# Four fused layers: queries and keys stacked from SBUF to SBUF, one copy of the input, another order in the gated layer, and stores put off into the scan

## The chip, the cores and the metric

The program runs on one core of one Trainium2 chip, all four layers in one launch. The metric is the device time of one execution in microseconds, the median over several runs. In the profile PE is TensorE, PEld its weight loads, DVE VectorE, ACT ScalarE, POOL GpSimd and SP SyncE, whose queue issues nearly all transfers.

## The reference

Four images of 64 x 64 positions with 128 channels pass through four layers, all in float32.

```python
# layer 0: 7x7 neighbourhood attention, 4 heads of 32, gated, with a residual
qkv = (x @ qkv_w + qkv_b).reshape(B, H, W, 3, HEADS, HEAD_DIM)
scores = einsum('bxyhd,bxyklhd->bxyhkl', q, kwin) + bias[None]
attn = softmax(scores.reshape(B, H, W, HEADS, k * k), axis=-1)
out = einsum('bxyhkl,bxyklhd->bxyhd', attn, vwin).reshape(B, H, W, C)
gate = sigmoid(relu(x @ g1_w + g1_b) @ g2_w + g2_b)
x = (out @ proj_w + proj_b) * gate + x
# layer 1: group norm, full attention over the 4096 positions, residual (not touched by the change)
# layer 2: gated product and layer norm
left = x @ W_left + b_left + x @ W_eq + b_eq
right_sum = sum(x @ W_right + b_right, axis=2, keepdims=True)
out = (left * right_sum * sigmoid(x @ W_gate + b_gate)) @ W_out + b_out
x = layer_norm(out + x, ln_scale, ln_bias)
# layer 3: depthwise convolution with silu, then a selective scan in four directions, gate, norm, Wout
```

## The kernel before

The layers follow one another: layer 0 until about 705 us, layer 1 until 2808, layer 2 until 3009, the convolution of layer 3 until 3489, its scan until the end. Each layer is a stage in which every engine runs a list of instructions written out by hand, one function per engine (`sync` for SP, `tensor`, `scalar`, `vector`, `gpsimd`), and waits on semaphores. A queue never overtakes itself: what is written behind a waiting instruction waits with it.

**Layer 0.** The 32 blocks `G` are eight image rows each, 512 positions. A block has four steps `n`, each a patch of 8 x 16 positions. A step computes for each head scores against a window of 14 x 22 keys (`score`, L350), a softmax on VectorE and ScalarE, transposes (L367), and the product with the gathered values (`attend`, L382). float32 products of queries and keys are made from two halves: `hl` holds for q and for k the rounded value and the remainder, and `qs` and `ks` hold them stacked three deep along 96 partitions, so that one matmul of 96 rows forms the three partial products. Beside its scores each step does one job for the block after next (`jobs`, L132): step 0 the k projection, step 1 q, step 2 v, step 3 `hide` (the hidden layer of the gate). `xn` and `xq` hold a block of the input in natural order and in the order of the patches; q and hide read the second.

The way of q and k into their stacks goes through DRAM. When ScalarE and VectorE have split a projection (L418, L461), SP stores both halves to the DRAM tensor `hls` (`part_out`, L200), and one step later waits for that store to land and loads three copies back (`stack`, L211 for q, L217 for k), each 32 partitions wide. Values go to DRAM too (`keep_v`, L222, into `vs`), and `bring` (L231) gathers three pieces of a patch's window for each step, one step ahead, with five buffers; it waits until `vs` of the neighbouring blocks has landed. `bias` (L193) loads one ninth of the position biases, 616 KB; three come at step 2 and three at step 12. `fetch` (L186, L190) loads the input two blocks ahead. In the loop of SP a step is: stacks of the step before, biases, the store or fetch of this step's job, then `bring(n + 1)`.

**Layer 2.** Chunks `g` of 512 positions, 32 in all, go through a pipeline: `front` turns a chunk (PE L1175, copied by ACT L1234), `rows` sums it (DVE L1303), `sum_` multiplies the sums with W_right (PE L1182, DVE L1300), `chunk` makes gate and left products (PE L1189, L1193; ACT L1253 the sigmoid; DVE L1289, L1294 the products), `tail` multiplies by W_out (PE L1201) and adds the input and takes the moments (DVE L1277 to L1283), every fourth chunk four square roots are taken together, ACT L1246 normalises, `turn` (PE L1210) turns the chunk back. At the start SP issues 13 weights and then the input.

**Convolution and scan.** `store_turned` (L1479) writes the transposed convolution output of an image to DRAM `ub`, two transfers of 2 MB; the last image's are the last thing that SP issues there. The scan's SP list starts with four loads of u from `ub`, then constants (L1805 to L1810), z (L1798), and then the steps `T`. VectorE's scan step is L1955 and L1968; after the third it reads wo (L1972).

Of the kernel before, what the change touches and what calls it, by code (L numbers as in the profile page):

```python
# [6 lines left out]
F32 = mybir.dt.float32  # L7
# [67 lines left out]
def layer0(nc, io, vs, hls, x1):  # L75
    with ExitStack() as ctx:
# [18 lines left out]
        xq = P.sb("xq", [128, 2, 512])  # L95
# [16 lines left out]
        kimg = ks[:].rearrange("p a (h w) -> p a h w", w=HW)  # L112
# [3 lines left out]
        xn_in, xq_in, split_out = P.slots("xn_in", 2), P.slots("xq_in", 2), [P.slots(f"split_out_{x}", 2) for x in "qk"]  # L116
        k_in, q_in, v_out = P.slots("k_in", 4), P.slots("q_in", 3), P.slots("v_out", 4)
# [59 lines left out]
        def sync(e):  # L177
            w = Waits(e)

            def fetch(G):  # L180
                b, rb = divmod(G, 8)
                s, sl = G % 2, slice(512 * rb, 512 * rb + 512)
                if G >= 2:
                    full(w, ("k", G - 2))
                    full(w, ("v", G - 2))
                e.dma_start(xn[:, s, :], io["xT"][b, :, sl]).then_inc(xn_in[s], 16)  # L186
                if G >= 2:
                    full(w, ("q", G - 2))
                    full(w, ("hide", G - 2))
                e.dma_start(xq[:, s, :], io["xqT"][b, :, sl]).then_inc(xq_in[s], 16)  # L190
# [4 lines left out]
            def part_out(what, G):  # L195
                u = 0 if what == "q" else 1
                emptied(w, (what, G))
                if G >= 4:
                    w.wait_ge(*((q_in[(G - 4) % 3], 48 * ((G - 4) // 3 + 1)) if u == 0 else (k_in[G % 4], 48 * (G // 4))))
                e.dma_start(hls[2 * (G % 4) + u].rearrange("s c n -> c s n"), f32(hl[:, G % 2, u])).then_inc(split_out[u][G % 2], 16)  # L200

            def stack(what, G):
                b, rb = divmod(G, 8)
                u = 0 if what == "q" else 1
                slot = hls[2 * (G % 4) + u]
                w.wait_ge(split_out[u][G % 2], 16 * (G // 2 + 1))
                if u == 0:
                    if G >= 3:
                        w.wait_ge(S_full, 16 * (G - 3) + 16)
                    for k, j in enumerate((0, 1, 0)):  # L210
                        e.dma_start(f32(qs[32 * k:32 * k + 32, G % 3]), slot[j].rearrange("(h p) n -> p h n", h=4)).then_inc(q_in[G % 3], 16)  # L211
                else:
                    last = min(G - 7, 8 * b - 1)
                    if last >= 0:
                        w.wait_ge(S_full, 16 * last + 16)
                    for k, j in enumerate((0, 0, 1)):
                        e.dma_start(f32(ks[32 * k:32 * k + 32, :, 512 * rb:512 * rb + 512]), slot[j].rearrange("(h p) n -> p h n", h=4)).then_inc(k_in[G % 4], 16)  # L217
# [23 lines left out]
            for job in (("q", 0), ("k", 0), ("k", 1)):  # L241
                part_out(*job)
            bias(0)
            for job in (("q", 0), ("k", 0), ("k", 1)):
# [6 lines left out]
            bring(0)  # L251
            stack("q", 1)
            fetch(2)
            fetch(3)
            for n in range(N + 6):
                for what, G in jobs(n - 1) if n else ():
                    if what in ("q", "k"):
                        stack(what, G)
# [6 lines left out]
                for what, G in jobs(n):  # L265
                    if what in ("q", "k"):
# [41 lines left out]
        def tensor(e):  # L308
            w = Waits(e)

            def project(what, G):
# [7 lines left out]
                if what in ("q", "k"):  # L319
                    X, ready, c0 = (xq, xq_in[s], 0) if what == "q" else (xn, xn_in[s], 128)  # L320
                    w.wait_ge(ready, 16 * (G // 2 + 1))
                    w.wait_ge(prepared, 3)
                    e.matmul(bank, wqkv[:, c0:c0 + 128], X[:, s, :], start=True, stop=True).then_inc(done, 1)
# [6 lines left out]
                elif what == "hide":  # L330
                    w.wait_ge(xq_in[s], 16 * (G // 2 + 1))
                    w.wait_ge(weights, 128)
                    e.matmul(bank[0:64, :], g1w[:], xq[:, s, :], start=True, stop=True).then_inc(done, 1)
# [6 lines left out]
            def score(n, h):  # L340
# [9 lines left out]
                e.matmul(psS[:, u % 3, 0:308], qs[:, G % 3, h, 128 * i4:128 * i4 + 128], kimg[:, h, kr:kr + 14, kc:kc + 22],  # L350
# [58 lines left out]
        def scalar(e):  # L409
            w = Waits(e)  # L410

            def project(what, G):
                if what in ("q", "k"):
                    t = 0 if what == "q" else 1
                    full(w, (what, G))
                    if G >= 2:
                        w.wait_ge(split_out[t][G % 2], 16 * (G // 2))
# [667 lines left out]
def layer2(nc, io, x2, x3t, K, V):  # L1085
    with ExitStack() as ctx:
# [25 lines left out]
        weights, conv_weights, x_in, out = P.sem("weights"), P.sem("conv_weights"), [P.slots(f"x_in{s}_", 2) for s in range(3)], P.slots("out", 2)  # L1112

        X_full, G_full, A_full, R_full, O_full = (P.sem(n) for n in ("X_full", "G_full", "A_full", "R_full", "O_full"))

        X_free, gated, rooted, normed, A_exped = P.sem("X_free"), P.sem("gated"), P.sem("rooted"), P.sem("normed"), P.sem("A_exped")
# [13 lines left out]
        def sync(e):  # L1130
            w = Waits(e)
            for dst, src in ((ident[:], io["ident"]), (wts[:, 0, :], io["L2_conv_W_left"]), (wts[:, 1, :], io["L2_conv_W_eq"]),
# [6 lines left out]
            def fetch(b):  # L1139
                for hf in range(2):  # L1140
# [23 lines left out]
        def tensor(e):  # L1164
            w = Waits(e)

            def front(g):
                b, ch = divmod(g, 8)
                u = X_use["front", g]
                w.wait_ge(x_in[b % 3][ch // 4], 16 * (b // 3 + 1))  # L1170
                w.wait_ge(weights, 208)
# [6 lines left out]
            def sum_(g):  # L1178
                w.wait_ge(rows, g + 1)
                if g:  # L1180
# [32 lines left out]
            for g in range(N + 11):  # L1213
# [4 lines left out]
                if 0 <= g - 3 < N:  # L1218
                    tail(g - 3)
                if 0 <= g - 2 < N:  # L1220
                    chunk(g - 2)
                if 0 <= g - 9 < N:
                    turn(g - 9)

        def scalar(e):
            w = Waits(e)
            w.wait_ge(prepared, 3)
            for g in range(N + 11):
                if g < N:
# [4 lines left out]
                    e.activation(xt[:, g % 3, :], psX[:, u % 2, :], ACT.Copy).then_inc(X_free, 1)  # L1234
                if 0 <= g - 4 < N and (g - 4) % 4 == 3:
# [12 lines left out]
                if 0 <= g - 2 < N:  # L1248
                    m = g - 2
                    w.wait_ge(G_full, m + 1)  # L1250
                    if m >= 2:
                        w.wait_ge(left, m - 1)
                    e.activation(ee[:, m % 2, :], psG[:], ACT.Sigmoid, bias=cols[:, 3:4]).then_inc(gated, 1)  # L1253
# [7 lines left out]
            w.wait_ge(conv_weights, 208)  # L1261
            e.activation(cA, cA, ACT.Exp).then_inc(A_exped, 1)

        def vector(e):
            w = Waits(e)
            w.wait_ge(weights, 208)
# [29 lines left out]
            for g in range(N + 11):  # L1296
# [7 lines left out]
                if 0 <= g - 4 < N and (g - 4) % 4 == 3:  # L1304
                    q = (g - 4) // 4
                    r = rstd[:, q % 3]
                    w.wait_ge(rooted, q + 1)
# [826 lines left out]
```

## Time and profile before

| what | us |
|---|---|
| median of 3 runs | 4264.14 (4262.52 to 4265.78) |
| the profiled execution | 4262.88 |
| its span in the trace | 4261.1 |
| TensorE busy | 3945.6 (93%) |
| VectorE busy | 3165.6 (74%) |
| ScalarE busy | 2748.0 (64%) |
| GpSimd busy | 1220.4 (29%) |

The busy shares are means over stages with different limits; a stage is read from its own stretch. Rows of the timeline give the start of an instruction, its duration, engine, line, what it writes and reads, how many were put together in the row, and in brackets the idle time in front of it with what ended it. For SP the duration of a transfer is that of its issue; when the data are there is a separate figure, the time to landing.

### The profile page before, as it was taken

The page shows a single profiled execution, that of the slowest core. Times are in us where ns is not written, and L with a number is a line of the kernel's source. Part 1 is how long each engine was busy: PE and PEld are TensorE (multiplying, and loading weights), DVE is VectorE, ACT ScalarE, POOL GpSimd, SP SyncE. Part 2 cuts the span into 40 slices and gives each one's busy share as a digit, 9 for nine tenths or more (in the row PEclk, how much of TensorE's full clock was granted, in tenths as well). Part 3 has the DMA queues.
Part 4 walks back from the last instruction along what each step waited for, and adds up shares of the span by engine and source line. Part 5 has one row for each costly group of instructions (what it writes and reads, how often), then busy time and mean ns, then how long its engine had stood idle before and what let it go on. Part 6 is the DMA issues. An engine that isn't in the chain of part 4 may idle for free. (4 is left out here: it accounts for less than half of the span.)

```text
span 4261.1 us, 73543 instructions
## 1 busy us (share of the span) xinstructions
PE 3945.6 (93%) x25466; PEld 3030.1 (71%) x25466; DVE 3165.6 (74%) x7667; ACT 2748.0 (64%) x6175; POOL 1220.4 (29%) x1284
## 2 busy tenths in 40 slices
PE   6999997999999999999999999967799977889899
PEld 4777776799888998889988999955566642333247
DVE  4777776677787777877777777758466659887775
ACT  4677776677776777767777666647443447776643
POOL 2444443100010000100002000024124448886753
PEclk8999998999999999999999999989899986887789
DMA  8878783000010000100001000032233344554446
GB/s 230 230 224 231 223 222 106 12 23 21 18 39 26 19 26 13 48 19 25 19 21 42 9 11 9 11 89 72 88 140 128 118 164 141 174 167 154 146 158 208
DMA packets 301022, 407.80 MB, mean 96 GB/s; under 512 B 36970, under 2 KB 165994, under 8 KB 299626
## 3 DMA queue, kind: packets, MB, share of 16 engines
q1 hardware_dynamic: 286778, 385.76, 29.6%
q0 software_dynamic: 12288, 16.92, 1.4%
q8 instruction: 204, 3.34, 0.3%
q14 instruction: 168, 1.38, 0.1%
q10 hardware_dynamic: 1584, 0.40, 0.0%
HBM read 251.52 MB, written 148.90 MB: 94 GB/s over the span
## 5 line engine op out<-in xcount | busy, mean ns | idle before, releaser
L931 ACT ACTIVATE l_ph<-l_T 128x512 fp32r<-128x512 f32 x1024 | 611.8, 597 | 548.9 <-PE l_T L836 548.9
L1048 DVE TENSOR_TENSOR l_pl<-l_T,l_ph 128x512 fp32r<-128x512 f32 x1024 | 707.2, 691 | 275.0 <-ACT l_ph L931 274.1
L1037 DVE CUSTOM_DVE_ANT_0 l_pr<-l_S,l_zero 128x512 f32<-128x512 f32 x1024 | 704.6, 689 | 74.9 <-PE l_S L759 11.6
L936 ACT ACTIVATE l_pr<-l_pr,l_st 128x512 f32<-128x512 f32 x1024 | 731.7, 715 | 1.1 <-DVE l_st L1043 1.0
L848 PE MATMUL l_O<-l_ph,l_vh 128*128 128x256 f32 x2048 | 661.7, 323 | 12.2 <-DVE l_pl L1048 11.9
L836 PE MATMUL l_T<-l_ident,l_pr 128*128 128x128 f32 x4096 | 612.9, 272 | 0.0
L836 PEld LDWEIGHTS l_T<-l_ident,l_pr 128*128 128x128 f32 x4096 | 507.9, 140 | 136.4 <-issue 0.2
L849 PE MATMUL l_O<-l_ph,l_vl 128*128 128x256 f32 x2048 | 577.9, 282 | 0.0
L850 PE MATMUL l_O<-l_pl,l_vh 128*128 128x256 f32 x2048 | 576.5, 282 | 0.0
L1080 POOL TENSOR_TENSOR l_xs<-l_xs,l_bob 128x128 f32<-128x128 f32 x128 | 57.4, 460 | 1643.4 <-DMA l_xs<-x 1642.3
L757 PE MATMUL l_S<-l_kh,l_qh 128*128 128x512 f32 x1024 | 417.4, 408 | 0.3 <-DVE l_kl L997 0.2
L848 PEld LDWEIGHTS l_O<-l_ph,l_vh 128*128 128x128 f32 x2048 | 388.8, 190 | 27.9 <-DVE l_pl L1048 24.1
L758 PE MATMUL l_S<-l_kh,l_ql 128*128 128x512 f32 x1024 | 406.8, 397 | 0.0
L759 PE MATMUL l_S<-l_kl,l_qh 128*128 128x512 f32 x1024 | 404.4, 395 | 0.0
L849 PEld LDWEIGHTS l_O<-l_ph,l_vl 128*128 128x128 f32 x2048 | 388.8, 190 | 0.0
L850 PEld LDWEIGHTS l_O<-l_pl,l_vh 128*128 128x128 f32 x2048 | 385.9, 188 | 0.0
L2017 POOL TENSOR_TENSOR l3b_du<-l3b_dt,l3b_u 128x512 f32<-128x512 f32 x256 | 328.2, 1285 | 164.6 <-DVE l3b_du L1955 130.7
L489 DVE CUSTOM_DVE_ANT_0 l_pr<-l_S,l_bm 128x308 f32<-128x308 f32 x512 | 238.5, 467 | 147.6 <-PE l_S L350 145.6
L1955 DVE TENSOR_TENSOR_SCAN l3b_du<-l3b_L,l3b_du 128x512 f32<-128x512 f32 x256 | 324.4, 1267 | 24.3 <-POOL l3b_du L2017 21.1
L1860 PE MATMUL l3b_C<-l_D,l3b_selwide 128*128 128x512 f32 x238 | 235.7, 991 | 68.8 <-DVE l_planes L1968 35.2
L439 ACT ACTIVATE l_pr<-l_pr,l_st 128x308 f32<-128x308 f32 x512 | 278.9, 548 | 10.5 <-DVE l_st L493 9.6
L367 PE MATMUL l_T<-l_ident,l_pr 128*110 128x128 f32 (+1 forms) x1536 | 274.1, 290 | 0.1
(259 smaller groups left out, 8175.2 us busy)
## 6 DMA issues: line engine op xcount, KB each, us to landing
l3b_u<-ub SPq DMA_DIRECT2D x128, 512.0 KB, 3.9
hls<-l_hl SPq DMA_DIRECT2D x64, 512.0 KB, 5.2
l_qs<-hls SPq DMA_DIRECT2D x96, 256.0 KB, 4.1
l_ks<-hls SPq DMA_DIRECT2D x96, 256.0 KB, 4.4
zs<-l_tmp SPq DMA_DIRECT2D x64, 256.0 KB, 2.2
ub<-l3a_u SPq DMA_DIRECT2D x32, 512.0 KB, 3.0
ub<-l_planes SPq DMA_DIRECT2D x8, 2048.0 KB, 10.4
l3b_z<-zs SPq DMA_DIRECT2D x64, 256.0 KB, 3.6
```

What stands on the lines that cost most here:

```text
L757: e.matmul(out, lh, rh, start=True, stop=False)
L758: e.matmul(out, ll, rh, start=False, stop=False)
L759: return e.matmul(out, lh, rl, start=False, stop=True)
L836: t = e.transpose(psT[:, i, 256 * k + 128 * q:256 * k + 128 * q + 128], pr[:, (2 * g + q) % 5, 128 * kt:128 * kt + 128], ident[:])
L848: e.matmul(out, vh[:, kt, :], ph[:, i, ks], start=(j == 0 and k == 0), stop=False)
L849: e.matmul(out, vl[:, kt, :], ph[:, i, ks], start=False, stop=False)
L850: t = e.matmul(out, vh[:, kt, :], pl[:, i, ks], start=False, stop=(j == 15 and k == 1))
L931: e.activation(ph[:, i, :], psT[:, i, :], ACT.Copy).then_inc(p_hi, 1)
L936: e.activation(pr[:, s, es], pr[:, s, es], ACT.Exp, bias=st[:, s, 9:10], scale=SC, accum_out=st[:, s, 10 + k:11 + k]).then_inc(exped, 1)
L1037: e.tensor_tensor_reduce(pr[:, s, ks], psS[:, bk, :], zero[:].broadcast_to([128, 512]), 1.0, -3.0e38, ALU.add, ALU.max, st[:, s, kc:kc + 1 ...
L1048: e.tensor_tensor(pl[:, i, :], psT[:, i, :], f32(ph[:, i, :]), ALU.subtract).then_inc(p_lo, 1)
L2017: e.tensor_tensor(tU[:, m % 3, :], tT[:, m % (2 * B), :], u, ALU.mult).then_inc(dued, 1)
```

## The change

In layer 0 the patch-ordered copy of the input and `xq` go; q and hide read `xn` through a view that puts its columns in patch order (`blocks`). `hls` goes; `qs` and `ks` become one tile `kq`, with three slots of q and eight of k, and twelve transfers from SBUF to SBUF per block put the halves of q and of k there, two columns of 512 for each partition in one transfer. `stack` is called once a block, at the q job, and the scores wait for one semaphore. `bring(n + 1)` comes first in a step. At the start `fetch(2)` follows directly on the first two stacks.

In layer 2 the identity matrix and the first half image, in four pieces, come ahead of the other weights; VectorE's order in an iteration becomes sums, rows, chunk, tail, then the work on the square root; TensorE's tail comes last, and ScalarE's sigmoid ahead of the normalisation. The exponential and the sign of cA move from layer 2 to ScalarE in the scan, between the first softplus batch and the first exponentials. The last image's `store_turned` leaves the convolution; the scan issues it as eight pieces of 512 KB at steps T = 1, 4, ..., 22, and the first three z loads move to steps 26 to 28.

```diff
-        ks = P.sb("ks", [96, 4, TOK], F32R)
-        qs = P.sb("qs", [96, 3, 4, 512], F32R)
+        kq = P.sb("kq", [96, 4, 11, 512], F32R)
...
+        def blocks(t):
+
+            return t.rearrange("p (r i c) -> p i r c", r=8, i=4)
...
-            def part_out(what, G):
...
-                e.dma_start(hls[2 * (G % 4) + u].rearrange("s c n -> c s n"), f32(hl[:, G % 2, u])).then_inc(split_out[u][G % 2], 16)
-
-            def stack(what, G):
...
-                w.wait_ge(split_out[u][G % 2], 16 * (G // 2 + 1))
...
+            def stack(G):
+
+                for what in ("q", "k"):
+                    emptied(w, (what, G))
+                if G >= 3:
+                    w.wait_ge(S_full, 16 * (G - 3) + 16)
+                halves = hl[:, G % 2].rearrange("p u j n -> p (u j) n")
+                q_at, k_at = G % 3, 3 + G % 8
+                for h in range(4):
+                    hs = slice(32 * h, 32 * h + 32)
+                    for k, which in enumerate((slice(0, 3, 2), slice(1, 3), slice(0, 4, 3))):
+                        e.dma_start(f32(kq[32 * k:32 * k + 32, h, q_at:k_at + 1:k_at - q_at, :]), f32(halves[hs, which, :])).then_inc(kq_in[G % 4], 16)
...
             bias(0)
-            for job in (("q", 0), ("k", 0), ("k", 1)):
-                stack(*job)
-            part_out("q", 1)
+            stack(0)
+            stack(1)
+            fetch(2)
             keep_v(0)
             keep_v(1)
+            fetch(3)
             bias(1)
+            bring(0)
             bias(2)
...
             for n in range(N + 6):
...
+                if n + 1 < N:
+                    bring(n + 1)
...
                 for what, G in jobs(n):
-                    if what in ("q", "k"):
-                        part_out(what, G)
+                    if what == "q":
+                        stack(G)
...
-                if n + 1 < N:
-                    bring(n + 1)
...
+                        e.matmul(bank, wqkv[:, 0:128], blocks(xn[:, s, :]), start=True, stop=True).then_inc(done, 1)
...
                 for x in near(G):
-                    w.wait_ge(k_in[x % 4], 48 * (x // 4 + 1))
-                w.wait_ge(q_in[G % 3], 48 * (G // 3 + 1))
...
+                    w.wait_ge(kq_in[x % 4], 192 * (x // 4 + 1))
...
+            e.dma_start(ident[:], io["ident"]).then_inc(ident_in, 16)
+            for k in range(4):
+                e.dma_start(x[:, 0, 4 * k:4 * k + 4, :], x2[0, 8 * k:8 * k + 8].rearrange("(t r) c d -> (r c) t d", r=2)).then_inc(x_first[k], 16)
...
-            store_turned(NI - 1)
...
+            def store_turned(i):
+
+                h, cs = i // 4, slice(1024 * (i % 4), 1024 * (i % 4) + 1024)
+                e.dma_start(ub[1, h, 3, :, cs], planes[:, 1, h, cs]).then_inc(K.turned_out[1], 16)
```

SP in the middle of layer 0, one block of four steps, in the kernel before; `l_hl` are the halves, `l_vg` the gathered values, `l_vst` the new values:

```order
L200 DMA hls<-l_hl 128x2x512
L231 DMA l_vg<-vs 110x1x128 x2
L231 DMA l_vg<-vs 88x1x128
L217 DMA l_ks<-hls 32x4x512 x3
L200 DMA hls<-l_hl 128x2x512
L231 DMA l_vg<-vs 110x1x128 x2
L231 DMA l_vg<-vs 88x1x128
L211 DMA l_qs<-hls 32x4x512 x3
L222 DMA vs<-l_vst 128x4x128
L231 DMA l_vg<-vs 110x1x128 x2
L231 DMA l_vg<-vs 88x1x128
L186 DMA l_xn<-in_xT 128x512
```

The same place after the change:

```order
L217 DMA l_vg<-vs 110x1x128 x2
L217 DMA l_vg<-vs 88x1x128
L203 DMA l_kq<-l_hl 32x2x512 x12
L217 DMA l_vg<-vs 110x1x128 x2
L217 DMA l_vg<-vs 88x1x128
L208 DMA vs<-l_vst 128x4x128
L217 DMA l_vg<-vs 110x1x128 x2
L217 DMA l_vg<-vs 88x1x128
L187 DMA l_xn<-in_xT 128x512
L217 DMA l_vg<-vs 110x1x128 x2
L217 DMA l_vg<-vs 88x1x128
```

Two stores and six loads in two places have become twelve transfers in one, and the gather that reads the new values now stands right behind their store.

VectorE in layer 2, one iteration before; `l_O` is the product of the tail, `l_ll` that of the chunk, `l_rs` the row sums:

```order
L1300 TENSOR_SCALAR l_rs<-l_R,l_cols 128x8
L1303 TENSOR_REDUCE l_rs<-l_xt 128x8
L1277 TENSOR_TENSOR l_planes<-l_O,l_planes 128x512
L1280 BN_STATS l_bn<-l_planes 128x6 x4
L1283 BN_AGGR l_mv<-l_bn 128x2 x4
L1289 SCALAR_TENSOR_TENSOR l_ll<-l_A,l_cols,l_rs 128x512
L1294 TENSOR_TENSOR l_ll<-l_ll,l_ee 128x512
```

and after:

```order
L1286 TENSOR_SCALAR l_rs<-l_R,l_cols 128x8
L1289 TENSOR_REDUCE l_rs<-l_xt 128x8
L1275 SCALAR_TENSOR_TENSOR l_ll<-l_A,l_cols,l_rs 128x512
L1280 TENSOR_TENSOR l_ll<-l_ll,l_ee 128x512
L1263 TENSOR_TENSOR l_planes<-l_O,l_planes 128x512
L1266 BN_STATS l_bn<-l_planes 128x6 x4
L1269 BN_AGGR l_mv<-l_bn 128x2 x4
```

The products of the chunk have moved ahead of the addition that reads `l_O`.

## Rows read from the trace of the kernel before

**Rows 1.** Busy time by stretch: PE, PEld, DVE, ACT, POOL; granted clock, DMA share, GB/s.

```profile
130.00:661.00 531.00, 508.69 (x5768) 399.85 (x5770) 410.79 (x1585) 386.18 (x1244) 242.20 (x414) 0.95 0.80 225
```

**Rows 2.** Timeline of TensorE: first scores of blocks 4, 14, 15 and 30.

```profile
130.18 0.60 PE L350 MATMUL l_S<-l_ks,l_qs 96*128 96x308 f32 x1 [6.77 <-issue]
...
334.05 0.72 PE L350 MATMUL l_S<-l_ks,l_qs 96*128 96x308 f32 x1
...
352.55 0.72 PE L350 MATMUL l_S<-l_ks,l_qs 96*128 96x308 f32 x1
...
661.21 0.42 PE L350 MATMUL l_S<-l_ks,l_qs 96*128 96x308 f32 x1
```

**Rows 3.** Waits of SP from 130 to 661: us in total, times, longest.

```profile
SPq L211 <- DMA hls<-l_hl: 66.9, 26, 3.6
SPq L217 <- DMA hls<-l_hl: 50.0, 26, 3.3
```

**Rows 4.** Timeline of SP in block 17.

```profile
403.24 0.41 SPq L200 DMA_DIRECT2D hls<-l_hl  x1
403.70 2.16 SPq L231 DMA_DIRECT2D l_vg<-vs  x3
408.40 1.97 SPq L217 DMA_DIRECT2D l_ks<-hls  x3
...
415.99 1.26 SPq L211 DMA_DIRECT2D l_qs<-hls  x3
417.29 0.43 SPq L222 DMA_DIRECT2D vs<-l_vst  x1
```

**Rows 5.** Landings: L211 from 415.5 to 418 us; issues by line, KB, us to landing.

```profile
L211 SPq DMA_DIRECT2D l_qs<-hls x3: 312/427/428, 416.0 to 416.8; - x3
...
DMA to landing us min/median/max: 3.0/3.8/4.3
...
vs<-l_vst SPq DMA_DIRECT2D x32, 256.0 KB, 4.7
...
zs<-l_tmp SPq DMA_DIRECT2D x64, 256.0 KB, 2.2
```

**Rows 6.** Timelines of TensorE and VectorE in block 17.

```profile
395.16 0.72 PE L350 MATMUL l_S<-l_ks,l_qs 96*128 96x308 f32 x1
...
400.03 1.12 PE L323 MATMUL l_P<-l_xq,l_wqkv 128*128 128x512 f32 x2
...
401.39 0.40 PE L350 MATMUL l_S<-l_ks,l_qs 96*128 96x308 f32 x1
...
402.96 0.74 DVE L461 SCALAR_TENSOR_TENSOR l_hl<-l_P,l_cols,l_hl 128x512 fp32r<-128x512 f32 x1
```

**Rows 7.** Timelines of VectorE, SP and TensorE at the start.

```profile
15.12 0.75 DVE L461 SCALAR_TENSOR_TENSOR l_hl<-l_F,l_cols,l_hl 128x512 fp32r<-128x512 f32 x1 [0.59 <-ACT l_hl L418]
...
37.70 0.37 SPq L186 DMA_DIRECT2D l_xn<-in_xT  x1
...
42.95 2.04 PE L323 MATMUL l_P<-l_xn,l_wqkv 128*128 128x512 f32 x2 [20.82 <-DMA l_xn<-in_xT]
```

**Rows 8.** Timeline of SP in the convolution: a transfer from SBUF to SBUF, 28x512.

```profile
3103.51 0.77 SPq L1496 DMA_DIRECT2D l_D<-l3a_dm  x1
```

**Rows 9.** Layer 2: timelines of VectorE and TensorE at its start, and one group by line.

```profile
2817.75 0.29 DVE L1267 TENSOR_TENSOR l_wts<-l_wts 128x128 f32<-128x128 f32 x1 [11.40 <-DMA l_bob<-in_L_conv_b_out]
...
2822.05 1.12 PE L1175 MATMUL l_X<-l_ident,l_planes 128*128 128x128 f32 x4 [16.75 <-DMA l_planes<-x]
...
L1277 DVE TENSOR_TENSOR l_planes<-l_O,l_planes 128x512 f32<-128x512 f32 x32 | 22.1, 689 | 13.8 <-PE l_O L1201 13.8
```

**Rows 10.** Timelines of SP and VectorE at the start of the scan.

```profile
3486.57 0.83 SPq L1479 DMA_DIRECT2D ub<-l_planes  x2
...
3502.74 1.22 DVE L1955 TENSOR_TENSOR_SCAN l3b_du<-l3b_L,l3b_du 128x512 f32<-128x512 f32 x1 [8.63 <-POOL l3b_du L2017]
...
3511.74 0.48 DVE L1972 TENSOR_SCALAR l3b_gw<-l3b_wo,l3b_cg 128x128 f32<-128x128 f32 x2 [3.22 <-DMA l3b_wo<-in_L_conv_Wout]
```

More of the change, by code:

```diff
@@ L72, in col, with layer0 @@
     return v.rearrange("(p a) -> p a", a=1)
-def layer0(nc, io, vs, hls, x1):
+def layer0(nc, io, vs, x1):
     with ExitStack() as ctx:
@@ L183, in fetch @@
                 if G >= 2:
-                    full(w, ("k", G - 2))
-                    full(w, ("v", G - 2))
+                    for what in ("k", "q", "v", "hide"):
+                        full(w, (what, G - 2))
                 e.dma_start(xn[:, s, :], io["xT"][b, :, sl]).then_inc(xn_in[s], 16)
[L187 to L190, printed above, removed]
@@ L330, in project @@
                 elif what == "hide":
-                    w.wait_ge(xq_in[s], 16 * (G // 2 + 1))
+                    w.wait_ge(xn_in[s], 16 * (G // 2 + 1))
                     w.wait_ge(weights, 128)
-                    e.matmul(bank[0:64, :], g1w[:], xq[:, s, :], start=True, stop=True).then_inc(done, 1)
+                    e.matmul(bank[0:64, :], g1w[:], blocks(xn[:, s, :]), start=True, stop=True).then_inc(done, 1)
                 else:
@@ L1139, in fetch @@
             def fetch(b):
-                for hf in range(2):
+                for hf in range(0 if b else 1, 2):
                     if b >= 3:
@@ L1169, in front @@
                 u = X_use["front", g]
-                w.wait_ge(x_in[b % 3][ch // 4], 16 * (b // 3 + 1))
-                w.wait_ge(weights, 208)
+                if g < 4:
+                    w.wait_ge(x_first[g], 16)
+                else:
+                    w.wait_ge(x_in[b % 3][ch // 4], 16 * (b // 3 + (0 if b == 3 and ch < 4 else 1)))
+                w.wait_ge(ident_in, 16)
                 if u >= 2:
@@ L1179, in sum_ @@
                 w.wait_ge(rows, g + 1)
+                w.wait_ge(weights, 192)
                 if g:
@@ L1223, in tensor @@
                     turn(g - 9)
+                if 0 <= g - 3 < N:
+                    tail(g - 3)
         def scalar(e):
@@ L1234, in scalar @@
                     e.activation(xt[:, g % 3, :], psX[:, u % 2, :], ACT.Copy).then_inc(X_free, 1)
+                if 0 <= g - 2 < N:
+                    m = g - 2
+                    w.wait_ge(G_full, m + 1)
+                    if m >= 2:
+                        w.wait_ge(left, m - 1)
+                    e.activation(ee[:, m % 2, :], psG[:], ACT.Sigmoid, bias=cols[:, 3:4]).then_inc(gated, 1)
                 if 0 <= g - 4 < N and (g - 4) % 4 == 3:
@@ L1260, in scalar @@
                     e.activation(o3[:, m % 2, :], psX[:, u % 2, :], ACT.Identity, bias=cols[:, 5:6], scale=cols[:, 4:5]).then_inc(X_free, 1)
-            w.wait_ge(conv_weights, 208)
-            e.activation(cA, cA, ACT.Exp).then_inc(A_exped, 1)
         def vector(e):
             w = Waits(e)
-            w.wait_ge(weights, 208)
+            w.wait_ge(weights, 192)
             e.tensor_tensor(wts[:, 0, :], wts[:, 0, :], wts[:, 1, :], ALU.add).then_inc(prepared, 1)
@@ L1318, in vector @@
                         e.tensor_scalar(rstd[:, q % 3, 0, :], mv[:, q % 3, :, 1], 1.0e-5, None, ALU.add).then_inc(spread, 1)
-                if 0 <= g - 2 < N:
-                    chunk(g - 2)
+                if 0 <= g - 4 < N and (g - 4) % 4 == 3:
+                    q = (g - 4) // 4
+                    r = rstd[:, q % 3]
+                    w.wait_ge(rooted, q + 1)
+                    e.reciprocal(r[:, 2, :], r[:, 1, :]).then_inc(inv, 1)
+                    w.wait_ge(inv, q + 1)
+                    e.scalar_tensor_tensor(r[:, 3, :], mv[:, q % 3, :, 0], -1.0, r[:, 2, :], ALU.mult, ALU.mult).then_inc(shift, 1)
         def gpsimd(e):
             w = Waits(e)
-            w.wait_ge(weights, 208)
+            w.wait_ge(weights, 192)
             for g in range(N):
@@ L1810, in sync @@
                 e.dma_start(dst, src, allow_slow_non_contiguous=True).then_inc(weights, 16)
-            for j in range(3):
-                fetch(j)
             for T in times:
@@ L1815, in sync @@
                     load(T // 2 + 4)
+                i, late = divmod(T - 1, 3)
+                if 0 <= i < 8 and not late:
+                    store_turned(i)
+                if T in (26, 27, 28):
+                    fetch(T - 26)
                 if T - 1 in gates:
@@ L1919, in scalar @@
                     e.activation(tT[:, m % (2 * B), :], psd[:, use["d", m] % 2, :], ACT.Softplus).then_inc(soft, 1)
+                if b == 0:
+                    e.activation(cA, cA, ACT.Exp).then_inc(A_ready, 1)
+                    w.wait_ge(A_ready, 1)
+                    e.activation(cA, cA, ACT.Copy, scale=-1.0).then_inc(A_ready, 1)
+                    w.wait_ge(A_ready, 2)
                 for m in batch:
@@ L2107, in program @@
     yz = nc.dram_tensor("yz", [NI, 2, C, TOK], F32).ap()
-    layer0(nc, io, vs, hls, x1)
+    layer0(nc, io, vs, x1)
     layer1(nc, io, x1, x1t, x2)
```

78 lines of the change are left out of this document (17 added, 61 removed).

## Prediction

> **What bounds the kernel now.** I read the table by stretches first, then the chain of first scores on TensorE, then the waits of SP, then SP's own timeline, and last the starts of layers 2 and of the scan.
>
> In layer 0 TensorE looks like the bound: busy 508.69 of 531 us with the clock near full [rows 1]. The starts of blocks say otherwise. Blocks 4 to 29 take 661.21 - 130.18 = 531.03 us, 20.42 each; block 14, which nothing held up, takes 352.55 - 334.05 = 18.50 [rows 2]. So 1.9 us of a block are no work of TensorE. Block 4 even starts behind a gap of 6.77 us, while the profile names no releaser ("issue").
>
> The queue that everything goes through is SP's. Over those 26 blocks it waits 66.9 + 50.0 us for its own stores to `hls` to land, 4.5 us a block [rows 3]. A block of SP can be added up [rows 4]: 12 gathers of v, 2.16 for three, 8.6; two stores to `hls` 0.8; the six stacked loads 1.97 + 1.26 = 3.2; v, xn and xq at 0.43 1.3; the `hls` waits 4.5. That is 18.4. The 2.0 that are left of the period are the wait for v, longer gathers and small gaps. SP has nothing to spare, and TensorE waits for it.
>
> **Layer 0, the period.** What goes from SP's turn: two stores, their two waits, six loads, xq: 0.8 + 4.5 + 3.2 + 0.4 = 8.9 us. What comes: twelve transfers from SBUF to SBUF. The trace has none of this form. The stacked loads bound the issue at 0.42 (1.26 for three) and 0.66 (1.97 for three) [rows 4]; above that stands another SBUF to SBUF transfer, `l_D`, at 0.77, but of 28 partitions [rows 8], as the gathers of 110 and 88 partitions are dear at 0.72. Transfers of 32 or 128 partitions stand at 0.4, and the new ones have 32, so I take 0.45: 12 x 0.45 = 5.4. The wait for v moves: the gather that needs the new v now stands right behind its store, so all of the landing counts less the 0.43 of the issue. The landing is 4.7 beside this traffic and 2.2 for a store of the same size on a quiet queue [rows 5]; with a third of the bytes gone I take the middle, 3.0 of wait (1.8 to 4.3). SP's turn after: 8.6 + 5.4 + 0.9 (v, xn) + 1.0 of gaps + 3.0 = **18.9** us, from 17.3 (0.42 and 1.8) to 20.8 (0.5 and 4.3).
>
> Two other loops must be shorter. TensorE's own block is 18.50 [rows 2]. The loop through the new stack: the q job's halves are split 403.70 - 395.16 = 8.54 us into the block [rows 6], the twelve issues end at 13.9, and a stacked load lands within 4.3 of its issue [rows 5]: 18.2. It just fits, so SP's turn of 18.95 decides: 26 x (18.95 - 20.42) = **-38 us**. (The wait for a split that is late would hold the following gathers, which are four steps ahead, on SP.)
>
> The stack moves 1.5 MB a block in pieces of 32 partitions. Three loads of 256 KB issued from 416.0 to 416.8 land between 3.0 after the first and 4.3 after the last [rows 5], so two of them take 421.1 - 419.0 = 2.1 us, about 245 GB/s. The Trainium skill, page "SBUF — State Buffer", section "Door 1: The DMA port swizzle", has a 32-partition transfer reach half of the ports, at 189 to 218 GB/s; the trace's 245 does not agree. By the page the stack would need 8.3 us instead of 6.4, and with its 2 us of completion the loop above would be 18.8; then the floor rival below could not go under that (an estimate from the page: 4181 in place of 4172).
>
> **Layer 0, the start.** TensorE waits 20.82 us for xn of block 2, which SP issues at 37.70 and which lands at 42.95 [rows 7]: ahead of it stand the `hls` waits, six stacked loads, two bias loads and a gather. After the change the stacks of blocks 0 and 1 start when the first halves are split, two jobs ahead of the row at 15.12 and so about 12.5 [rows 7]; 24 x 0.45 = 10.8 us of issue follow, and the fetch comes at about 23.3. With 5.25 to landing that is 28.6, and 3.6 MB ahead of it at 225 GB/s [rows 1] reach to 28.5 from 12.5; I take 30.2: **-12.7**. Blocks 0 to 3 keep their 87 us (42.95 to 130.18); their two bias bursts of 1.8 MB stay. That may be too timid, since the stack now leaves ahead of the burst.
>
> **q and hide through a strided view.** Two jobs a block read eight rows of 16. A q job is two matmuls of 512 columns in 1.12 us, 1.1 ns a column; a score reads rows of 22 out of 64 and takes 0.40 for 308, 1.3 ns with its fixed part [rows 6]. I take nothing; the bounds are none and a doubling, 2 x 1.1 = 2.2 us of TensorE a block.
>
> **Layer 2.** Today x is issued behind 13 weight loads; TensorE waits until 2822.05, although VectorE has its weights at 2817.75 [rows 9]. Now x goes first in pieces, and the weights come last: with four more issues ahead of them, 4 x 0.45, they land about 2819.5. VectorE and ScalarE take up the first tile from there, not from 2822.05 plus the transposes: **-3** (0 to -4). In the loop VectorE waits 13.8 us over 26 times for TensorE's output product, which it asks for too early in its order [rows 9]. With `chunk` ahead of `tail` on VectorE and `tail` last on TensorE the product has an iteration's worth of other work before it is read. VectorE's other work stays, so I take most of that wait, **-12** (-15 to 0). The Exp of cA leaves the tail; it lay under the last store's landing, so nothing.
>
> **Scan start.** Two stores of 2 MB are issued at 3486.57 and the first u loads queue behind them: the first scan comes at 3502.74 after a wait of 8.63, and VectorE waits again for wo until 3511.74 [rows 10]. Without the 4 MB the queue is free; SP's list up to wo still ends near 3501.3 (its memset waits and 12 issues of 0.6), wo lands 2.2 later at 3503.5 [rows 5], and VectorE is at that point of its list at about 3503: **-8.7** (-5 to -10), with 0.6 of the cA work on ScalarE already in it. The eight pieces of 512 KB go out over 24 steps of 1.9 us: 4 MB in 45 us, 93 GB/s beside the loads; I count nothing.
>
> **Sum.** -38.2 - 12.7 - 15 - 8.7 = -74.6. The profiled execution took 4262.88 us with a span of 4261.1, the median is 4264.14; the sum on the first gives 4188.3, on the median 4189.5. **4189.**
>
> **Rivals.**
> 1. *The floor.* Issues at 0.42 and v landing in 2.2 bring SP's turn under 18.5, and TensorE runs block after block without a stop: 26 x 1.92 = 49.9, with -12.7, -18 and -10 together -90.6: 4172. For it: 32-partition loads at 0.42 [rows 4]; against it, the stack loop of 18.2 has 0.3 to spare.
> 2. *Dear issues, slower.* Twelve transfers at the 0.77 of `l_D` [rows 8] are 9.2; SP's turn is 22.7, and 26 x 2.3 = +60. With the other terms (-36.4) +24: 4287. It decides from a turn of 21.8, an issue of 0.69. For it: the only SBUF to SBUF row near in size; against it: 28 partitions.
> 3. *Strided reads cost.* At half of the bound, 1.1 us, TensorE's block is 19.6: 26 x 0.8 = -21 in place of -38, 4206.
> 4. *The waits only change place*: the v wait at 4.3 and issues at 0.5 give 20.8, +10 in place of -38; with -4 in layer 2 and -5 in the scan, 4251.
>
> **How the numbers follow.** The forecast (turns of 18.6 to 20.3) 0.48, the floor 0.22, strided 0.08, waits that change place 0.10, dear issues 0.12. Leaving out the dear issues and the extremes of the waits, the range is 4168 to 4252. A measurement tells some 0.2%, 8.5 us, from no change. Faster: 0.48 + 0.22 + 0.08 and half of the fourth, 0.83; same 0.05; slower 0.12.
>
> **What would show it.** In SP's timeline of after: twelve `l_kq` issues in 5.0 to 6.0 us a block, right or wrong for the main term; a wait of the gather for `vs` of about 3 us a block; block starts of TensorE 18.9 apart, with idle time before the first score of a block well under the 1.9 of today. Blocks of 18.5 would mean rival 1, q jobs above 1.12 us rival 3, issues near 0.77 rival 2. The first long wait of TensorE should end near 30; the wait for `l_O` in layer 2 nearly go; the first scan come some 5 us sooner after the convolution's end than now, and the read of wo 8.7 sooner. The prediction falls if the landing of the stack, not its issue, sets the start of a block.

## The result and the profile after

The changed kernel takes 4249.79 us (median of 12 runs) beside 4263.55 for the kernel before; the ratio is 0.9965, with a 95% interval of 0.9956 to 0.9974. That is 15 us or 0.35% faster, where 75 us were forecast. The time lies within the range, 2 us below its upper end (4252).

By layer, from the first instruction of one to the first of the next in the two profiled executions (spans 4261.1 and 4249.4 us):

| layer | before | after | difference | forecast |
|---|---|---|---|---|
| 0 | 704.8 | 727.3 | +22.5 | -50.9 |
| 1 | 2104.3 | 2103.8 | -0.5 | 0 |
| 2 | 200.1 | 172.2 | -27.9 | -15 |
| convolution | 480.0 | 481.0 | +1.0 | 0 |
| scan | 771.9 | 765.0 | -6.9 | -8.7 |

So the part from which most was expected lost time, and the rest gained more than it. In the timelines of TensorE and SP in layer 0 of the changed kernel:

```profile
30.11 2.04 PE L304 MATMUL l_P<-l_xn,l_wqkv 128*128 128x512 f32 x2 [9.40 <-DMA l_xn<-in_xT]
...
127.69 0.60 PE L330 MATMUL l_S<-l_kq 96*128 96x308 f32 x1 [9.06 <-DMA l_kq<-l_hl]
...
682.37 0.39 PE L330 MATMUL l_S<-l_kq 96*128 96x308 f32 x1 [1.15 <-DMA l_kq<-l_hl]
```

```profile
415.04 7.78 SPq L203 DMA_DIRECT2D l_kq<-l_hl  x12
422.86 2.23 SPq L217 DMA_DIRECT2D l_vg<-vs  x3
425.14 0.47 SPq L208 DMA_DIRECT2D vs<-l_vst  x1
427.99 2.47 SPq L217 DMA_DIRECT2D l_vg<-vs  x3
430.64 0.36 SPq L187 DMA_DIRECT2D l_xn<-in_xT  x1
431.06 4.62 SPq L217 DMA_DIRECT2D l_vg<-vs  x6
436.10 7.82 SPq L203 DMA_DIRECT2D l_kq<-l_hl  x12
```

The first long wait of TensorE ends at 30.11 in place of 42.95 [rows 7], as forecast. From block 4 to block 30 it is (682.37 - 127.69) / 26 = 21.33 us a block, 0.9 more than the 20.42 before [rows 2]. SP's turn from one stack to the next is 436.10 - 415.04 = 21.06: the twelve issues take 7.78, not 5.4, and 2.4 us pass between the end of the store of v and the gather behind it (425.61 to 427.99). Over all 24 blocks from 6 to 29 the twelve issues took 8.4 us on average, because one in most stacks takes 1.0 to 1.9 instead of 0.6.

What a block then waits for is the landing of its stack. The last of the twelve transfers issued from 436.10 lands at 446.64, and the first score that reads it follows at once:

```profile
446.78 0.39 PE L330 MATMUL l_S<-l_kq 96*128 96x308 f32 x1 [0.17 <-DMA l_kq<-l_hl]
```

In 22 of the 25 blocks from 5 to 29 the first score starts 0.14 us behind the last landing. The other three (7, 15 and 23) are the last of an image and need no keys of a next block.

SP's waits between 130 and 661 us (total, times, longest), and the table by stretches (PE, PEld, DVE, ACT, POOL; clock, DMA share, GB/s), which answers to [rows 1] and [rows 3]:

```profile
SPq L217 <- DMA vs<-l_vst: 53.2, 19, 4.3
SPq L203 <- DVE l_hl L441: 10.9, 10, 1.6
SPq L217 <- PE l_O L362: 8.9, 16, 1.1
SPq L63 <- DMA vs<-l_vst: 8.1, 3, 2.9
```

```profile
130.00:661.00 531.00, 494.65 (x5542) 387.42 (x5542) 395.65 (x1523) 372.65 (x1200) 233.57 (x400) 0.94 0.58 155
```

The 117 us of waits for `hls` are gone and the transfers move 155 GB/s in place of 225, but the time SP waits for v has grown from 20.7 to 53.2 us (a gather's second wait, which L63 holds, adds 3.2 before and 8.1 after), and its issues have taken the rest.

TensorE's stops cost more than their own length. In this stretch TensorE is idle for 531.00 - 494.65 = 36.4 us, 1.5 a block. Behind a long stop, such as the one that ends at 127.69, the granted clock is 0.50 (there until 133 us). Its mean in the stretch is 0.94, so that another 1.3 us a block are lost to the lower of the two clock levels, 1.2 GHz (an estimate, 0.06 of 21.3). Together they are about the 2.8 us by which a block is longer than the 18.5 of a free one [rows 2].

Layer 2 and the start of the scan after the change: the table by stretches, the group of the line that adds the tail's product, then the timelines of VectorE:

```profile
2860.00:2980.00 120.00, 107.30 (x591) 73.98 (x590) 117.59 (x385) 104.97 (x197) 64.16 (x41) 1.00 0.26 83
```

```profile
L1263 DVE TENSOR_TENSOR l_planes<-l_O,l_planes 128x512 f32<-128x512 f32 x32 | 21.8, 682 | 0.2 <-PE l_O L1189 0.2
```

```profile
3492.35 1.23 DVE L1951 TENSOR_TENSOR_SCAN l3b_du<-l3b_L,l3b_du 128x512 f32<-128x512 f32 x1 [2.99 <-POOL l3b_du L2013]
...
3498.51 0.67 DVE L1968 TENSOR_SCALAR l3b_gw<-l3b_wo,l3b_cg 128x128 f32<-128x128 f32 x2 [0.39 <-DMA l3b_wo<-in_L_conv_Wout]
```

VectorE is now busy 117.59 of 120 us in the middle of layer 2: it is the bound there, and its wait for the tail's product fell from 13.8 us [rows 9] to 0.2. In the scan, counted from the stage's first load (3484.42, before 3489.18), VectorE reads wo after 14.1 us in place of 22.6 [rows 10], 8.5 sooner.

### The profile page after: what moved, and what is told of

Read it like the earlier page. It is cut to its first block and busy times, and to the rows that moved or that the text cites. A ratio compares the mean times of both kernels' runs of the same rounds, so it can differ in the third digit from the quotient of the medians.

```text
span 4249.4 us, 73556 instructions
## 1 busy us (share of the span) xinstructions
PE 3954.3 (93%) x25466; PEld 3038.4 (72%) x25466; DVE 3166.3 (75%) x7667; ACT 2744.4 (65%) x6175; POOL 1219.7 (29%) x1283
## 5 line engine op out<-in xcount | busy, mean ns | idle before, releaser
L828 PEld LDWEIGHTS l_O<-l_ph,l_vh 128*128 128x128 f32 x2048 | 388.7, 190 | 27.9 <-DVE l_pl L1028 24.0
L330 PE MATMUL l_S<-l_kq 96*128 96x308 f32 x512 | 228.6, 448 | 54.7 <-DMA l_kq<-l_hl 52.5
```

Source lines behind the costliest of these rows:

```text
L828: e.matmul(out, vh[:, kt, :], ph[:, i, ks], start=(j == 0 and k == 0), stop=False)
```

## The experiments

Each kernel is compared by its ratio to the kernel before on the same chip; the changed kernel has 0.9965. One hundredth of a ratio is 43 us.

**Which part brings what.** Layer 0 of the kernel before, everything else as changed:

```diff
-    layer0(nc, io, vs, x1)
+    hls = nc.dram_tensor("hls", [8, 2, C, 512], F32).ap()
+    layer0(nc, io, vs, hls, x1)
...
```

> Layer 0 of the kernel before (queries and keys through DRAM, two input copies), all other parts as changed. Theory: the changed layer 0 loses 22.5 us by itself, and the other layers gain 34 in spite of it (layer 2 -27.9, scan -6.9, convolution +1, layer 1 -0.5): 4263.5 - 34 = 4229, 20 us under the changed kernel. Rival: the gains of layer 2 and the scan depend on when layer 0 ends or on what it leaves in the queues; then the time stays near 4250.

Measured: 4227.36 us, ratio 0.9904 (0.9887 to 0.9921), 26 us less than the changed kernel. Without the new layer 0 the change is worth more than with it.

**Issues or bytes.** Six transfers of 256 KB in place of twelve of 128 KB, and, apart from it, twelve transfers of half the columns:

```diff
+                for u, at in enumerate((q_at, k_at)):
+                    for k in range(3):
+                        hs = slice(32 * (k + u), 32 * (k + u) + 32)
+                        e.dma_start(f32(kq[32 * k:32 * k + 32, :, at, :]), f32(halves[hs])).then_inc(kq_in[G % 4], 16)
...
```

> The changed kernel with six transfers of 256 KB a block in place of twelve of 128 KB: the same bytes from SBUF to SBUF into the same places, half the issues; the halves that land are not the right ones, so layer 0 computes something else in the same time. Theory (issues, 0.64 us each, stand between the split and the first score): the stack takes 3.9 us of SP, the loop through TensorE falls from 20.5 to about 16, and the block period from 21.3 to 18.5-19.2: 55 to 73 us off, 4180 to 4195. Rival (bytes or their landing through 32 partitions set it): the period stays at 21 and the time within 10 us of 4250.

```diff
+                end = 512 if G < 8 else 256
...
+                        e.dma_start(f32(kq[32 * k:32 * k + 32, h, q_at:k_at + 1:k_at - q_at, 0:end]), f32(halves[hs, which, 0:end])).then_inc(kq_in[G % 4], 16)
```

> The changed kernel with twelve transfers a block that from block 8 on carry only the first 256 of 512 columns: half the bytes, as many issues; layer 0 computes with old columns. Theory of the issues: the period of the blocks stays near 21, at most the landing is some 0.5 us shorter; 4235 to 4250. Rival of the bytes: blocks 9 to 29 fall towards 18.5 and the time by 40 us or more.

Measured: 0.9917 (0.9897 to 0.9937) with six issues and 0.9921 (0.9901 to 0.9941) with half the bytes (two runs each), each about 20 us less than the changed kernel; blocks come every 20.5 us with six issues and every 20.8 (blocks 9 to 29) with half the bytes. Neither theory had that: each halving helps a little, none brings the block to 18.5. One stack of the changed kernel, one with six issues, and all of the stacks with half the bytes (issue duration least, median, most in ns, first and last start; then the time to landing):

```profile
L203 SPq DMA_DIRECT2D l_kq<-l_hl x12: 596/601/674, 436.1 to 443.3; - x12
...
DMA to landing us min/median/max: 2.5/3.2/3.6
```

```profile
L203 SPq DMA_DIRECT2D l_kq<-l_hl x6: 634/840/1321, 424.6 to 429.1; - x6
...
DMA to landing us min/median/max: 4.6/5.9/7.0
```

```profile
L204 SPq DMA_DIRECT2D l_kq<-l_hl x259: 587/597/1964, 199.9 to 640.3; - x130
```

An issue costs 0.60 for 128 KB and 0.60 for 64 KB: it does not go by the bytes. The issues of 256 KB cost 0.84 in the median. But the first two of this train took 0.67 and 0.63, as the first two of a train of twelve do (0.66 and 0.64 in the median), and the four behind them 0.84 to 1.32. So 0.84 is not the price of the form alone; what holds the later ones is not shown. Six issues save only 2.7 us of SP (a train of 5.7 in place of 8.4). And now the data are the slower train: the first lands at 424.6 + 4.6 = 429.2, the sixth at 429.1 + 7.0 = 436.1, five times 256 KB in 6.9 us or 190 GB/s. The Trainium skill, page "SBUF — State Buffer", section "Door 1: The DMA port swizzle", gives partitions 0 to 31 a rate of 189 GB/s for a transfer of 1 MiB and about 218 as the asymptote. The trace of this run agrees with that range: its stacks of blocks 6 to 29 run at 194 GB/s in the median (165 to 218). The prediction had set the figures aside because of 245 GB/s in loads from DRAM. That the ports are the cause here is not shown: the transfers of a stack go to three groups of 32 partitions, and no run changes that.

From the first issue to the last landing a stack takes 11.15 us in the changed kernel, 11.10 with six issues and 10.35 with half the bytes (means of blocks 6 to 29). Halving the issues leaves the data as the slower train, and halving the bytes leaves the issues, so neither shortens the stack by much. The store of v also lands later behind larger transfers (4.4 us in the median, against 3.2): SP's wait for it is 76.5 us with six issues, against 53.2.

**The two loops, one at a time.** Two waits come back each block: SP waits for the landing of v, and TensorE waits for the stack, which cannot start before q is split. One kernel moves every job one step ahead (k at step 3, q and the stack at step 0, v at 1), one moves all but v (the fetch then follows v, one step later), one moves v alone with its store:

```diff
-            G, i = n // 4 + 2, n % 4
+            G, i = (n + 1) // 4 + 2, (n + 1) % 4
...
-        before = [("q", 0), ("k", 0), ("k", 1), ("v", 0), ("q", 1), ("v", 1), ("hide", 0), ("open", 0), ("hide", 1), ("open", 1)]
+        before = [("q", 0), ("k", 0), ("k", 1), ("v", 0), ("q", 1), ("v", 1), ("hide", 0), ("open", 0), ("hide", 1), ("open", 1), ("k", 2)]
```

> The changed kernel with the jobs of layer 0 one step sooner (k of a block at step 3, q and with it the stack at step 0, v at 1, hide at 2), nothing else. Theory (the loop split - twelve issues - landing - first score is the bound): the loop has 4.5 us more, so it is no bound any more, and the gather has a step between the store of v and itself; SP's turn remains, 8.8 + 8.3 + 1.4 and at most 1.5 of wait, 18.5 to 20: period 19.5, 47 us off, about 4203 (4185 to 4223). Rival (SP's queue itself is full, or the transfers are slow): the period stays at 20.5 or more and the time above 4228.

```diff
+            G, i = (n + 1) // 4 + 2, (n + 1) % 4
+            return [(("k", "q", "hide", "v")[i], G)] if G < NB else []
...
```

> As the kernel with the jobs one step sooner, but with v left at step 2 and hide moved to step 1: the stack's loop has its 4.5 us more, and the gather still stands right behind the store of v. If the loop (split, twelve issues, landing) alone held the changed kernel, the blocks come at 18.5 and the time stays at 4170. If the wait for v on SP is a bound of its own (SP's turn 8.8 + 8.3 + 1.4 + 2 to 2.7 of wait = 20.5 to 21.2), the blocks come at 20.5 or more and the time lies between 4220 and 4242. Taken as likelier: the second, some 4228.

```diff
+            G, i = n // 4 + 2, n % 4
+            G += i == 3
+            return [(("k", "q", "hide", "v")[i], G)] if G < NB else []
...
+            keep_v(2)
             bias(1)
```

> The changed kernel with only the v job moved: v of the block after next is made and stored one block of steps ahead of the gather that reads it (v at step 3 for the next block, hide at step 2); k, q and the stack stay at steps 0 and 1. It is the other half of the pair with v left in place. SP's wait for v is gone, its turn is 18.5; the loop from the split (8.5 us into the block) over the stack (first issue to last landing 11.2 in the changed kernel) stays at 19.7 and, with steps at half clock behind each stop, 20 to 20.8. If both are bounds, the time is 4210 to 4235; if SP's turn alone was the bound, the blocks come at 18.5 and the time is 4165 to 4180.

| jobs that go sooner | ratio (interval) | us a block |
|---|---|---|
| none (the changed kernel) | 0.9965 (0.9956 to 0.9974) | 21.3 |
| k and q, with the stack | 0.9930 (0.9913 to 0.9946) | 21.2 |
| v | 0.9881 (0.9861 to 0.9900) | 20.5 |
| both | 0.9778 (0.9763 to 0.9792) | 18.6 |

With v left in place, SP waits from 130 to 650 us above all for v; the stack itself (L203) is held for only 2.2 us in all:

```profile
SPq L217 <- DMA vs<-l_vst: 52.1, 18, 3.4
...
SPq L217 <- PE l_O L364: 3.5, 7, 0.6
SPq L203 <- ACT l_gt L404: 2.2, 4, 0.7
```

SP is full: that is its turn, as the prediction drew it, with the stack at its real price. TensorE still waits for the landing there (29.4 us), because SP comes to the stack only 9.6 us into the block, although the split ends after 4.5. With v alone moved, SP waits for the others instead, and TensorE for the stack:

```profile
SPq L218 <- PE l_O L364: 33.1, 25, 5.2
SPq L204 <- DVE l_hl L443: 29.8, 24, 1.9
```

```profile
PE l_S L332 <- DMA l_kq<-l_hl: 20.7, 19, 2.0
```

That is the loop of split, stack and first score: the stack starts 9.3 us into the block, right behind the split, and its last landing is 11.3 us later (means of blocks 7 to 28), together 20.5, the period. With both moved (4169.78 us; blocks 4 and 30, SP's timeline, and the stretch):

```profile
117.30 0.60 PE L330 MATMUL l_S<-l_kq 96*128 96x308 f32 x1 [7.38 <-DMA l_kq<-l_hl]
...
600.42 0.42 PE L330 MATMUL l_S<-l_kq 96*128 96x308 f32 x1
```

```profile
403.11 8.47 SPq L203 DMA_DIRECT2D l_kq<-l_hl  x12
411.62 2.22 SPq L217 DMA_DIRECT2D l_vg<-vs  x3
413.89 0.47 SPq L208 DMA_DIRECT2D vs<-l_vst  x1
414.41 2.12 SPq L217 DMA_DIRECT2D l_vg<-vs  x3
...
421.53 8.78 SPq L203 DMA_DIRECT2D l_kq<-l_hl  x12
```

```profile
130.00:600.00 470.00, 470.00 (x5644) 369.44 (x5645) 401.15 (x1552) 379.26 (x1222) 238.08 (x407) 1.00 0.67 177
```

TensorE is busy all of the 470 us at full clock, and SP's turn is 421.53 - 403.11 = 18.42. The time is lower than expected (4185 to 4223) because the wait for v fell to 8.1 us in all, where up to 1.5 a block were allowed for. Each wait hid behind the other: removing one gives 0.2 or 0.8 us a block, removing both 2.7. This kernel is 80 us faster than the changed one by the ratios, and the fastest tried.

**Was the new path needed?** The same move in layer 0 of the kernel before, through DRAM:

```diff
-                for what, G in jobs(n - 1) if n else ():
+                for what, G in jobs(n - 1):
...
+            part_out("k", 2)
...
```

> Layer 0 of the kernel before (through DRAM) with its jobs one step sooner, all other parts as changed; beside the 4227 of the same without the move. Theory (before, SP's queue is full by itself: 18.4 of issues and hls waits and 2 more): the period stays near 20 and the time at 4210 to 4230. Rival (before, too, the loop through the landing was the bound, as in the changed kernel): the period falls to 18.5-19 and the time to 4175-4190; then the SBUF path was not needed for the gain.

Measured: 0.9903 (0.9888 to 0.9918), beside 0.9904 without the move. SP waits no less for its own stores when they leave sooner:

```profile
SPq L211 <- DMA hls<-l_hl: 68.1, 26, 5.8
SPq L217 <- DMA hls<-l_hl: 67.6, 25, 3.3
```

So the old path was bound by SP's queue, waits for its own stores included, and moving the jobs frees nothing there; the new path pays only with the jobs moved.

**The bias bursts.** Blocks 0 to 3 cost 127.69 - 31.16 = 96.5 us after the change, and 86.2 before it. In the changed kernel VectorE waits 6.26 us until 54.71 for the bias that SP issues from 49.18, behind the stack, and TensorE 9.06 until 127.69 (above). On top of the kernel with all jobs sooner, the loads were first put ahead of the loop, then singly behind the step's own transfers:

```diff
-                if n == 2:
-                    for k in range(3, 6):
-                        bias(k)
-                elif n == 12:
-                    for k in range(6, 9):
-                        bias(k)
+                if n in (9, 13, 17):
+                    bias((n + 15) // 4)
...
```

> The kernel with the jobs one step sooner, and the two bursts of three bias loads taken apart: 1 to 5 ahead of the loop, 6, 7 and 8 at steps 9, 13 and 17. Theory (the bursts of 1.8 MB hold the stack and the v of blocks 2 and 4): the gap of 7.4 us ahead of block 4 and its half-clock steps go, and the 1.5 of block 1: 10 us off, 4160. Rival: the first five loads now delay the first v and the first scores as much; no change, 4170.

```diff
+                if n in (0, 2, 3, 14, 18, 22):
+                    bias({0: 3, 2: 4, 3: 5, 14: 6, 18: 7, 22: 8}[n])
...
```

> The kernel with the jobs one step sooner, with one bias load at a time behind the step's own transfers: 3, 4, 5 at steps 0, 2, 3 and 6, 7, 8 at steps 14, 18, 22. Theory (a burst right ahead of the stack holds the block behind it): the gap of 7.4 us ahead of block 4 and 1.5 us in block 1 go with their half-clock steps, 8 to 10 us off 4170: ratio to the kernel before 0.9755 in place of 0.9778. Rival (SP's turn of 18.4 leaves no room, any load put in costs its time later): ratio 0.978 to 0.980.

Measured: 0.9788 (0.9774 to 0.9803) and 0.9780 (0.9763 to 0.9796), neither clear of 0.9778. In the second, blocks 0 to 3 do run free (34.91 to 108.09, 73.2 us in place of 82.8 with the bursts), but the time is lost again in later blocks:

```profile
108.09 0.55 PE L326 MATMUL l_S<-l_kq 96*128 96x308 f32 x1
...
129.35 0.39 PE L326 MATMUL l_S<-l_kq 96*128 96x308 f32 x1 [2.34 <-DMA l_kq<-l_hl]
```

A likely reason, argued and not shown: without the bias loads SP's issues and the gaps between them fill 18.0 us of a block of 18.5 (means of the kernel with all jobs sooner), which leaves a queue that fell behind little room to catch up. Why in the kernel with the bursts the blocks from 5 on stay undisturbed, and here not, was not found out.

**The order in layer 2.** VectorE's and TensorE's order put back, ScalarE's kept; and the reverse:

```diff
+                if 0 <= g - 3 < N:
+                    tail(g - 3)
                 if 0 <= g - 2 < N:
                     chunk(g - 2)
                 if 0 <= g - 9 < N:
                     turn(g - 9)
-                if 0 <= g - 3 < N:
-                    tail(g - 3)
```

> The changed kernel with the order of the iteration in layer 2 put back on VectorE and TensorE; the early input and the sigmoid ahead of the normalisation on ScalarE stay. Theory (the order on VectorE and TensorE brings the 25 us of the loop): layer 2 grows from 172 to 192-197 us, the time to 4270-4275. Rival (ScalarE's order brings half of it): layer 2 at 180-187, the time at 4258-4265.

```diff
-                    e.activation(ee[:, m % 2, :], psG[:], ACT.Sigmoid, bias=cols[:, 3:4]).then_inc(gated, 1)
                 if 0 <= g - 4 < N and (g - 4) % 4 == 3:
...
+                    e.activation(ee[:, m % 2, :], psG[:], ACT.Sigmoid, bias=cols[:, 3:4]).then_inc(gated, 1)
```

> The changed kernel with ScalarE's sigmoid in layer 2 put back behind the square root and the normalisation, the new order on VectorE and TensorE kept. VectorE now asks for the gate right after the row sums, so it would wait for four normalising instructions (1.65 us) in each iteration and for two table loads in every fourth: layer 2 grows from 172 to 200-225 us, the time by 30 to 50. Rival (ScalarE is early enough): below 4255.

Measured: 1.0109 (1.0094 to 1.0125) with a layer 2 of 234.6 us, 62 more than the changed kernel and 34 more than the kernel before; and 1.0040 (1.0025 to 1.0054) with 198.6 us. Waits in layer 2 of the first, and of the second:

```profile
ACT l_ee L1228 <- PE l_G L1177: 78.7, 31, 5.8
...
PE l_O L1189 <- DVE l_ll L1280: 56.1, 31, 5.0
```

```profile
DVE l_ll L1280 <- ACT l_ee L1241: 23.2, 17, 2.5
```

Neither order is worth anything without the other: a sigmoid that comes first on ScalarE waits for a product that TensorE forms only behind the tail, and a chunk that comes first on VectorE waits for a sigmoid behind the normalisation. Both expectations had the direction; the first was three times too small.

**The stores of the last image** and the z loads as before:

```diff
+            store_turned(NI - 1)
...
-                i, late = divmod(T - 1, 3)
-                if 0 <= i < 8 and not late:
-                    store_turned(i)
-                if T in (26, 27, 28):
-                    fetch(T - 26)
```

> The changed kernel with the last image's two stores of 2 MB put back at the end of the convolution and the three z loads ahead of the scan's loop; the work on cA stays in the scan. Theory (the stores held the first loads and wo): the first scan step comes 5 us later, wo 8, the scan takes 771 to 773 us in place of 765, the time +6 to +8. Rival (the gain of the scan came from the order of the z loads): no change within 2 us.

Measured: 0.9992 (0.9982 to 1.0002), 11 us more than the changed kernel. The scan takes 773.8 us, 8.8 more, the convolution 2.5 less, as expected together; VectorE waits for wo again:

```profile
3514.89 0.48 DVE L1966 TENSOR_SCALAR l3b_gw<-l3b_wo,l3b_cg 128x128 f32<-128x128 f32 x2 [3.49 <-DMA l3b_wo<-in_L_conv_Wout]
```

The rest is in layer 0, which is the same code in both: layer 1 starts at 736.3 here, and at 727.3, 732.9 and 735.0 in three other profiles of the same layer 0. The +22.5 of the first table comes from the shortest of these four.

## Why the prediction was wrong

- **What bounds the kernel before: right.** SP's queue, full with issues and waits for `hls`; moving the jobs changes nothing there (0.9903 beside 0.9904).
- **The term that failed: "Transfers of 32 or 128 partitions stand at 0.4, and the new ones have 32, so I take 0.45: 12 x 0.45 = 5.4".** An issue costs 0.60 and 0.04 to the next, and with the slow one in most stacks 8.4 us a block, 0.70 each. The prediction's own bound was 0.42 to 0.66, and its second rival turned at 0.69; it took the price from transfers to and from DRAM, although the one row of an SBUF to SBUF transfer stood at 0.77. Its sum for SP's turn with 8.4 in place of 5.4 is 21.9, and with the measured wait for v (2.35, not 3.0) 21.3. Measured between the stacks of blocks 6 and 29 are 21.28: issues 17.1 (gathers 8.3, the stack 7.9, v and xn 0.8), gaps 1.0, waits for v 2.35, for the split 0.5 and for the gather's buffers 0.35. Layer 0 missed by 73 us, 26 x (21.33 - 18.95) = 62 of it by the period, and 10 in blocks 0 to 3.
- **"It just fits": the loop through the stack** was put at 18.2 with 5.4 of issues, below the turn of SP. With the measured 11.2 from first issue to last landing it is 19.7, and with the split 9.2 us into the block instead of 8.5, 20.5: a second bound beside SP's turn, shown by moving v alone. The prediction had named the sign, "if the landing of the stack, not its issue, sets the start of a block", and in 22 of 25 blocks the landing does.
- **The start: the number right (30.1 for 30.2), in part by luck.** The 24 issues took 15.5 us, not 10.8, but they began at 10.75, not 12.5, and xn landed 3.7 us after its issue at 26.37, not 5.25. "Blocks 0 to 3 keep their 87 us" was wrong: the bias that block 1 needs now stands behind a stack of 7.8 us, and the second burst shortly ahead of one; 10.3 us were lost again by block 4.
- **q and hide through the view cost nothing: right.** The q product takes 0.648 us a matmul (L302) and took 0.647 (L323 on xq), the means of their groups by line; the hide product takes 0.618 in both.
- **Layer 2: the wait it named went, but the gain is twice its size and does not come of the order it named alone.** "I take most of that wait, -12" counted one wait of VectorE; 25 us of the loop went. VectorE is busy 135.6 of 200 us before and 135.8 of 172 after: its waits for the turned chunk (9.5 to 3.4), for the chunk's products and the gate (8.2 to 1.9) and for the square root (4.3 to 0.6) fell too. The sum gave it all to VectorE's and TensorE's order. With ScalarE's old order these two leave layer 2 at 198.6, so ScalarE's order, which has no term in the sum, is needed as well. The -3 at the start came as 2.8 (first tile at 11.4 us from the stage's first issue, before 14.2).
- **The scan's start: right**, -8.5 at the read of wo for -8.7; 6.9 remain in the scan and 1.0 is lost in the convolution.
- **The rivals.** The second, dear issues, happened in layer 0 at a price between the two rows; that the total still fell is due to layer 2. That the time lies inside the range, and beside the fourth rival's 4251, is luck: that rival had issues at 0.5 (measured 0.70), the wait for v at 4.3 (2.35) and layer 2 at -4 (-27.9), and these errors cancel.

## What to carry to other kernels

Price an added transfer by a row of the same kind at both ends, source and destination, and where such a row is missing, let the forecast follow the dear end of the bound if the term is multiplied by hundreds. When a queue's wait and a latency loop are nearly equally long, taking one away shows almost nothing; move both, and look at the engine behind them. In a ring of engines that is reordered, look at all the idle time of the engine that becomes the bound, not at one wait in the list, and at the order of every engine in the ring: here the order of VectorE and TensorE and that of ScalarE were worth nothing without each other.

## What was not expected of the hardware

A transfer from SBUF to SBUF over 32 partitions holds the issuing queue for 0.60 us in the median whether it carries 64 or 128 KB, against 0.42 for 256 KB out of DRAM (as the q loads of [rows 4]). With 256 KB such transfers follow one another at 190 GB/s in the stack shown, those out of DRAM to 32 partitions at 245 [rows 5]. And one issue in most stacks of twelve, and at least one in every stack of six of twice the size (blocks 6 to 29), takes 1.0 us or more, up to 2.1, for no reason that the profile names.
